# Two conditioned attention layers on eight cores: x ahead of the weights in the head, embedding steps and wide rows later, GpSimd held until xT_lo

## The chip, the cores and the metric

The kernel runs on all 8 cores of one Trainium2 chip. Each core computes 4 of the 32 sequences, with the same program and its own data. The metric is the device time of the slowest core, in microseconds (us).

## What is computed

Two layers on x of shape (32, 128, 512). In layer 0, attention is linear; in layer 1 it is a softmax over scores. Both end in a modulation by a condition (FiLM), SiLU, a product and a residual. Cut to what matters:

```python
def layer0(x, emb, src_mask):          # H = 16 heads of 32
    xn = layernorm(x) * norm_scale + norm_bias
    q, k, v = xn @ Wq + bq, xn @ Wk + bk, xn @ Wv + bv
    k = where(src_mask == 1, -inf, k); v = where(src_mask == 1, 0, v)
    q = softmax(q, over the 32 of a head)
    k = softmax(k, over the 128 positions)
    attn = einsum('bhse,bhsd->bhed', k, v)
    y = einsum('bhtd,bhed->bhte', q, attn)
    scale, shift = split(silu(emb) @ film_emb_W + film_emb_b)
    h = layernorm(y) * (1 + scale) + shift
    return x + silu(h) @ film_out_W + film_out_b

def layer1(x, emb, src_mask):          # the same, but
    att = einsum('bnhl,bmhl->bnmh', q, k) + (1 - mask) * -1e6
    y = einsum('bnmh,bmhl->bnhl', softmax(att, axis=2), v)
```

## The kernel before

**Tiling.** A core's 4 sequences are 2 pairs; a unit u is a pair in a layer (u = 0, 1 in layer 0, u = 2, 3 in layer 1), and s = 0, 1 is the sequence in the pair. The 512 channels are C = 4 chunks of 128. Every fp32 product is formed as three products in a shorter format: the operand is split in an upper part (`w_hi`, `xT_hi`, `u_hi`, a cast) and a remainder (`w_lo`, `xT_lo`, a subtraction), and hi x hi, hi x lo and lo x hi are summed in PSUM.

**Names.** PE is TensorE, ACT ScalarE, DVE VectorE, POOL GpSimd, SP SyncE. Weights come as 32 pieces of 512 KB in the order of `PIECES`: layer 0's K, Q, V in two halves each (0 to 5), eight embedding pieces (6 to 13), its output weight OW (14, 15), then layer 1's K, Q, V (16 to 21), embedding (22 to 29) and OW (30, 31). They pass through a ring `raw` of 4 slots: piece i is loaded only when piece i - 4 has been used (`piece_used`). A weight piece is used when its remainder is formed: on DVE for layer 0's K and Q (`lower_weight`), on GpSimd for the others (`lower`, two subtractions of 128x512 a piece). An embedding piece is used when `embed` has multiplied it.

**Order.** Each engine has its instructions in an order written out by hand at the end of its block; semaphores tie them. SP's queue (lines 351 to 375) issues x of the first pair, pieces 0 to 3, x of the second pair (line 359) and the bias rows `wide` (line 360, 1 MB after the broadcast), then the pieces in order, with `spread_k(0)` between pieces 25 and 26.

**Head.** DVE takes the statistics of x and norms it, PE turns it (`turn_x`, into `bank_t`), `x_scale` scales it with columns from `cols` (ACT two chunks, DVE two), `x_upper` and `x_parts` form `xT_hi` and `xT_lo`. Before this ACT casts K's two weight halves (`upper(0, KW, ...)`), and DVE forms the first remainder. PE fills its time with 18 and 6 products of `ident` (`keep_warm`; one product is two records). K of unit 0 goes column block by column block (`k0`, `by_columns`): four blocks f of 256 columns into `bank_a`, 13 products each with the bias. `k_shift` takes the maximum over positions and subtracts it, 512 columns at a time.

**Layer 0 further on.** Q and V follow by rows (`q0`, `v_rows`), with steps of the embedding product (`embed(0, k)`, into `bank_t`) between them; `turn_embedding` turns its sum, DVE forms the modulation from it (`film_of`). GpSimd waits for `film_done` before it forms OW's remainders, then comes `y_root`, which releases the norm of y.

**Into layer 1.** After `out_add(0, 1)` unit 2's x is normed, turned and split (`x_scale(2)`, `x_parts(2)`; DVE lines 1206 to 1211). At that time GpSimd forms the remainders of layer 1's Q and V (lines 477 to 480), then `y_root(1, 0)`, `y_root(1, 1)`, `bias_res(2)`, `v_mask`. PE does `k1(0, 0)`, whose last four products of a block need `xT_lo`, then attention of unit 1, `k1(0, 1)`, `q1(0, 0)`, `embed(1, 0)`, `embed(1, 2)` and `turn_y(1, ...)`.

Of the kernel before, what the change touches and what calls it, by code (L numbers as in the profile page):

```python
# [27 lines left out]
P = 128  # L28
# [41 lines left out]
WARM_START, WARM_TURNED = 18, 6  # L70
# [28 lines left out]
def build():  # L99
# [14 lines left out]
    with ExitStack() as ctx:  # L114
# [124 lines left out]


# [80 lines left out]
        def _(sp):  # L321
# [24 lines left out]
            def store(u):  # L346
                for s in range(2):
# [12 lines left out]
            sp.dma_start(wide[:].rearrange("p n d -> p (n d)"),  # L360
                         wide_dram.rearrange("(a n) d -> a (n d)", a=1).broadcast_to([P, 4 * D])).then_inc(wide_in, 16)
# [16 lines left out]
        def _(pool):  # L378
# [97 lines left out]
            root(2, 1)  # L476
            lower(1, QW, 0)
# [23 lines left out]
        def _(act):  # L501
# [37 lines left out]
            def k_expose(p, h):  # L539
                act.wait_ge(k_shifted, 2 * p + h + 1)  # L540
                nc.scalar.activation(k_exp[:, 2 * h:2 * h + 2], k_exp[:, 2 * h:2 * h + 2], ACT.Exp).then_inc(k_exped, 1)
# [114 lines left out]
            upper(0, VW, 1)  # L656
            k_expose(0, 0)
# [88 lines left out]
        def _(pe):  # L746
# [34 lines left out]
            def lower_rows(out, m, s, lhs_lo, row=False):  # L781
# [3 lines left out]
                if row:  # L785
                    pe.wait_ge(picks_cleared, 4)
                    pe.wait_ge(rows_done, 2)
                    last = nc.tensor.matmul(out, pick_q[0:P // 2], rows[0:P // 2, 0, :], start=False, stop=True)
                return last

# [6 lines left out]
            def by_columns(bank, m, f, stop, first_of=None):  # L797
# [8 lines left out]
                if first_of == 0:  # L806

                    for c in range(C):
                        term(w_hi, xT_hi, c, start=(c == 0))
                    pe.wait_ge(xlo_done, 2)  # L810
                    for c in range(C):
                        term(w_hi, xT_lo, c)
                    weights_ready(pe, 0, KW)
                    for c in range(C):
                        last = term(w_lo, xT_hi, c, stop=(stop and c == C - 1))
                    return out, last
# [8 lines left out]

            def k0(p, h):
                if h == 0:
                    need(pe, qT_done, p)
                if p == 0 and h == 0:
                    pe.wait_ge(w_upper, UPPERS.index(PLACE["w", 0, KW, 1]) + 1)  # L830
                for f in (2 * h, 2 * h + 1):
                    out, _ = by_columns(bank_a, KW, f, False, p if f == 0 else None)
                    if p == 0 and f == 0:
                        pe.wait_ge(rows_cleared, 3)
                        pe.wait_ge(rows_done, 1)
                        pe.wait_ge(mask_rows_done, 1)

                    last = nc.tensor.matmul(out, rows[:, 1, f * P:(f + 1) * P], mask_rows[:, p * PT:(p + 1) * PT],
                                            start=False, stop=True)
# [113 lines left out]
            def embed(n, k):  # L953
# [266 lines left out]

# [396 lines left out]
```

## Time and profile before

| | us |
|---|---|
| median of 3 runs | 188.9 (187.79 to 189.64) |
| profiled execution, its own time | 188.32 |
| its span, slowest core (5) | 186.8 |
| the other cores | 184.6 to 186.7 |
| PE busy | 173.4 (93%) |
| DVE, ACT, POOL busy | 120.5, 85.3, 70.1 |

The span is from the first to the last instruction of a core. Engine times are shares of core 5's span; an engine that is busy need not be the one that sets the end, which the chain of waits tells. The clock that the throttle granted to PE is 1.00 at its full level and 0.50 at its lower one. A matmul's record includes its way through the array, so that records overlap; the pace is the distance between starts.

### The profile page before, as it was taken

How to read it: one execution, taken by the hardware profiler on the slowest of the kernel's cores; microseconds unless marked ns; L12 is line 12 of the kernel's file. 1: busy time of each engine (PE TensorE's matmuls, PEld its weight loads, DVE VectorE, ACT ScalarE, POOL GpSimd, SP SyncE). 2: the span in 40 equal slices, each digit the busy share in tenths (PEclk: the TensorE clock that was granted, in tenths of full speed). 3: DMA queues.
4: the chain of work that ended last, by engine and by line, in shares of the span. 5: the costliest groups of instructions: out<-in, count | busy, mean ns of one | idle time of the engine just before them, and what ended most of it. 6: DMA issues, size and time to landing. Idle time of an engine off the chain costs nothing.

```text
span 186.8 us, 3600 instructions; the slowest of 8 cores (184.6 to 186.8 us)
## 1 busy us (share of the span) xinstructions
PE 173.4 (93%) x1096; PEld 142.9 (76%) x1096; DVE 120.5 (65%) x274; ACT 85.3 (46%) x130; POOL 70.1 (38%) x104
## 2 busy tenths in 40 slices
PE   5937999999999999859999999999999999999893
PEld 5936976677996788759978667788999757789681
DVE  4649899755588896695559477803137897024781
ACT  4669838145667464911435022756323500534350
POOL 7500097940579445992530320207543111001100
PEclk9995799999999999988999999999999999999999
DMA  4999858666851600346169793000004280100012
GB/s 134 267 290 288 240 175 254 172 225 206 247 152 76 219 7 0 111 130 212 32 143 315 198 188 143 4 0 0 4 0 110 48 172 12 56 4 2 0 58 112
DMA packets 12477, 23.37 MB, mean 125 GB/s; under 512 B 1189, under 2 KB 7333, under 8 KB 12330
## 3 DMA queue, kind: packets, MB, share of 16 engines
q1 hardware_dynamic: 12168, 23.09, 42.7%
q8 instruction: 9, 0.15, 0.3%
q10 hardware_dynamic: 290, 0.05, 0.2%
q14 instruction: 10, 0.08, 0.1%
HBM read 18.94 MB, written 1.05 MB: 107 GB/s over the span
## 4 chain that ended last, share of the span: by engine, by line
PE 73%; DVE 9%; issue 6%; DMA 5%; ACT 3%; POOL 1%; SPq 1%; DVEq 0%; POOLq 0%; ACTq 0%
PE bank_a L804 14%; PE bank_b L804 6%; DMA raw<-stream 5%; PE bank_t L966 4%; PE bank_b L779 4%; PE bank_y L1059 4%; PE bank_a L779 3%; PE bank_b L1034 3%; PE bank_a L1034 3%; PE bank_t L1059 3%; PE bank_y L912 2%; PE bank_y L945 2%; PE bank_b L784 2%; PE bank_a L784 1%; PE bank_y L904 1%
## 5 line engine op out<-in xcount | busy, mean ns | idle before, releaser
L425 POOL TENSOR_TENSOR w_lo<-raw,w_hi 128x512 fp32r<-128x512 f32 x24 | 31.6, 1347 | 32.2 <-ACT w_hi L509 22.5
L804 PE MATMUL bank_a<-xT_hi,w_hi 128*128 128x256 f32 x64 | 18.0, 317 | 4.1 <-ACT xT_hi L537 3.8
L509 ACT CAST w_hi<-raw 128x1024 fp32r<-128x1024 f32 x16 | 16.3, 1044 | 8.6 <-DMA raw<-stream 7.1
L804 PE MATMUL bank_a<-xT_hi,w_lo 128*128 128x256 f32 x64 | 17.5, 310 | 0.0
L804 PEld LDWEIGHTS bank_a<-xT_hi,w_hi 128*128 128x128 f32 x64 | 13.4, 215 | 4.4 <-issue 4.4
L431 POOL TENSOR_TENSOR v<-v,cols_sb 128x512 f32<-128x512 f32 x4 | 4.5, 1116 | 29.0 <-DVE v L1259 29.0
L804 PE MATMUL bank_a<-xT_lo,w_hi 128*128 128x256 f32 x64 | 11.6, 308 | 2.3 <-DVE xT_lo L1211 2.2
L804 PEld LDWEIGHTS bank_a<-xT_hi,w_lo 128*128 128x128 f32 x64 | 13.5, 216 | 0.2 <-issue 0.2
L1338 DVE TENSOR_SCALAR yz<-bank_y,film 128x128 f32<-128x128 f32 x28 | 9.5, 404 | 5.4 <-PE bank_y L912 5.2
L804 PEld LDWEIGHTS bank_a<-xT_lo,w_hi 128*128 128x128 f32 x64 | 9.9, 215 | 2.7 <-issue 2.7
L394 POOL TENSOR_TENSOR y_rstd<-y_moments,eps 128x1 f32<-128x1 f32 x8 | 1.6, 194 | 26.9 <-DVE y_moments L1324 26.9
L617 ACT ACTIVATE prob<-bank_a,score_off 128x512 f32<-128x512 f32 x8 | 5.4, 687 | 13.6 <-PE bank_a L1038 13.6
L1312 DVE RECIPROCAL y_sum<-bank_y 128x16 f32<-128x16 f32 (+1 forms) x5 | 1.2, 236 | 14.8 <-PE bank_y L1059 13.4
L411 POOL TENSOR_TENSOR res<-res,wide_rows 128x512 f32<-128x512 f32 x8 | 10.5, 1340 | 0.0
L1275 DVE SCALAR_TENSOR_TENSOR kT<-bank_a,cols_sb,kT 128x256 fp32r<-128x256 f32 x8 | 3.5, 480 | 10.8 <-ACT kT L597 10.8
L750 PE MATMUL bank_a<-ident 128*128 128x128 f32 x48 | 8.3, 351 | 1.9 <-POOL ident L441 1.9
L779 PE MATMUL bank_a<-w_hi,xT_hi 128*128 128x512 f32 x24 | 9.8, 407 | 0.0
L750 PEld LDWEIGHTS bank_a<-ident 128*128 128x128 f32 x48 | 8.0, 263 | 1.9 <-issue 1.9
L779 PE MATMUL bank_a<-w_lo,xT_hi 128*128 128x512 f32 x24 | 9.4, 392 | 0.0
L591 ACT CAST u_hi<-yz 128x512 fp32r<-128x512 f32 (+1 forms) x10 | 5.3, 535 | 8.0 <-DVE yz L1347 8.0
L585 ACT ACTIVATE z_tanh<-yz 128x512 f32<-128x512 f32 (+1 forms) x10 | 5.4, 545 | 7.4 <-DVE yz L1338 7.3
L1059 PE MATMUL bank_y<-v,prob 128*128 128x99 f32 x64 | 8.7, 279 | 0.0
(210 smaller groups left out, 477.2 us busy)
## 6 DMA issues: line engine op xcount, KB each, us to landing
raw<-stream SPq DMA_DIRECT2D x32, 512.0 KB, 6.5
q_wide<-qT SPq DMA_DIRECT2D x8, 256.0 KB, 5.5
wide_rows<-wide SPq DMA_DIRECT2D x1, 1024.0 KB, 15.4
k_wide<-kT SPq DMA_DIRECT2D x8, 128.0 KB, 2.9
out<-res SPq DMA_DIRECT2D x4, 256.0 KB, 2.0
res<-x SPq DMA_DIRECT2D x2, 256.0 KB, 3.5
res<-x SPq DMA_DIRECT2D x1, 512.0 KB, 12.5
cols_sb<-cols ACTq DMA_DIRECT2D x1, 46.0 KB, 8.7
```

Source lines behind the costliest of these rows:

```text
L411: nc.gpsimd.tensor_tensor(out=res[:, pair(u), s], in0=res[:, pair(u), s], in1=wide[:, n], op=ALU.add).then_inc(res_biased, 1)
L425: nc.gpsimd.tensor_tensor(out=w_lo[:, m, 2 * h + j], in0=raw[:, slot_of(i), j * D:(j + 1) * D], in1=w_hi[:, m, 2 * h + j].bitcast(F32), op ...
L509: nc.scalar.copy(w_hi[:, m, 2 * h:2 * h + 2].rearrange("p c d -> p (c d)"), raw[:, slot_of(i)]).then_inc(w_upper, 1)
L585: nc.scalar.activation(z_tanh[:, s, at], z[:, s, at], ACT.Tanh).then_inc(tanh_done, 1)
L750: nc.tensor.matmul(bank_a[:, 1, 0:P], ident[:], ident[:], start=True, stop=True)
L779: nc.tensor.matmul(out, lhs_hi(c, s), w[:, m, c, :], start=(c == 0 and w is w_hi), stop=False)
L784: last = nc.tensor.matmul(out, lhs_lo(c, s), w_hi[:, m, c, :], start=False, stop=(not row and c == C - 1))
L804: return nc.tensor.matmul(out, w[:, m, c, f * P:(f + 1) * P], x[:, c].rearrange("p s t -> p (s t)"), start=start, stop=stop)
L966: last = nc.tensor.matmul(bank_t[tile * DH:(tile + 1) * DH, 0], cond_pad[:, k + j, :], raw[:, slot_of(pieces[j]), h * D:(h + 1) * D], star ...
L1034: nc.tensor.matmul(bank, kT[:, ks, c, s, :], q_wide[:, qs, c, s].rearrange("p h t -> p (h t)"), start=(k == 0), stop=False)
L1059: last = nc.tensor.matmul(bank[:, c // 2, k * V1:(k + WIDE) * V1], prob[:, n % 4, h, :], v1[:, s, c * HC + h:c * HC + h + WIDE, :].rearran ...
L1338: last = nc.vector.tensor_scalar(z[:, s, c], z_bank(u, s, c), film[:, layer(u), 0, c, n:n + 1], film[:, layer(u), 1, c, n:n + 1], ALU.mult ...
```

## The change

- ACT and DVE scale and split x of unit 0 before they cast K's weight and form its remainders. The first bias row (`rows_parts(0)`, `rows_upper(0)`) comes after Q's.
- `WARM_TURNED` goes from 6 to 10 products.
- K of unit 0 (`k0_first`) puts its four blocks into four half banks, `bank_a` and `bank_t`. All hi x hi products of the first weight half come first, then those of the second, then the products with `xT_lo`, and those with `w_lo` last. DVE reads it block by block (`k_shift_first`), with two maxima and two subtractions of 256 columns for each half.
- The first Q and V row products (`first_rows`) ask for `w_lo` last.
- PE's order in layer 0: `embed(0, 0)` after both `q0`, `embed(0, 2)` after both `v_rows`, `embed(0, 6)` after `v_times_k`, `turn_embedding(0)` after `k0(1, 0)`. `embed(0, 0)` waits for `k_shifted`, as `bank_t` holds K.
- The load of `wide` leaves SP's queue and is issued by ACT after V's casts.
- GpSimd waits for `xlo_done` 6 (both parts of unit 2's `xT_lo`) before layer 1's Q and V remainders.

```diff
-WARM_START, WARM_TURNED = 18, 6
+WARM_START, WARM_TURNED = 18, 10
+        def k_bank(f):
+            return (bank_a, bank_t)[f % 2][:, f // 2, 0:PT]
+        def k_count(p, h):
+            return 2 * (h + 1) if p == 0 else 4 + h + 1
...
             sp.dma_start(res[:, 1], x_dram[1]).then_inc(x_in[1], 16)
-            sp.dma_start(wide[:].rearrange("p n d -> p (n d)"),
-                         wide_dram.rearrange("(a n) d -> a (n d)", a=1).broadcast_to([P, 4 * D])).then_inc(wide_in, 16)
...
             root(2, 0)
             root(2, 1)
+            pool.wait_ge(xlo_done, 6)
             lower(1, QW, 0)
...
-            upper(0, KW, 0)
-            upper(0, KW, 1)
             act.wait_ge(cols_in, 16)
             x_scale(0)
             x_upper(0)
+            upper(0, KW, 0)
+            upper(0, KW, 1)
             rows_upper(1)
-            rows_upper(0)
             upper(0, QW, 0)
             upper(0, QW, 1)
+            rows_upper(0)
...
             upper(0, VW, 0)
             upper(0, VW, 1)
+            act.dma_start(wide[:].rearrange("p n d -> p (n d)"),
+                          wide_dram.rearrange("(a n) d -> a (n d)", a=1).broadcast_to([P, 4 * D])).then_inc(wide_in, 16)
...
+            def first_rows(out, m, s, lhs_hi, lhs_lo, row=False):
+                pe.wait_ge(w_upper, UPPERS.index(PLACE["w", 0, m, 1]) + 1)
+                for c in range(C):
+                    nc.tensor.matmul(out, lhs_hi(c, s), w_hi[:, m, c, :], start=(c == 0), stop=False)
+                for c in range(C):
+                    nc.tensor.matmul(out, lhs_lo(c, s), w_hi[:, m, c, :], start=False, stop=False)
+                weights_ready(pe, 0, m)
+                for c in range(C):
+                    last = nc.tensor.matmul(out, lhs_hi(c, s), w_lo[:, m, c, :], start=False, stop=(not row and c == C - 1))
...
+            def k0_first():
+                pe.wait_ge(x_scaled_a, 2)
+                pe.wait_ge(x_scaled_v, 2)
+                outs = [k_bank(f) for f in range(C)]
+                def term(w, x, f, c, start=False):
+                    nc.tensor.matmul(outs[f], w[:, KW, c, f * P:(f + 1) * P], x[:, c].rearrange("p s t -> p (s t)"), start=start, stop=False)
+                pe.wait_ge(xhi_a, 1)
+                for h in range(2):
+                    pe.wait_ge(w_upper, UPPERS.index(PLACE["w", 0, KW, h]) + 1)
+                    if h == 1:
+                        pe.wait_ge(xhi_v, 1)
+                    for c in (2 * h, 2 * h + 1):
+                        for f in range(C):
+                            term(w_hi, xT_hi, f, c, start=(c == 0))
+                pe.wait_ge(xlo_done, 2)
+                for f in range(C):
+                    for c in range(C):
+                        term(w_hi, xT_lo, f, c)
+                weights_ready(pe, 0, KW)
+                for f in range(C):
+                    for c in range(C):
+                        term(w_lo, xT_hi, f, c)
+                    if f == 0:
+                        pe.wait_ge(rows_cleared, 3)
+                        pe.wait_ge(rows_done, 1)
+                        pe.wait_ge(mask_rows_done, 1)
+                    last = k_bias(outs[f], 0, f)
+                    if f % 2:
+                        last.then_inc(k_done, 1)
...
             def v_rows(u, s):
                 if layer(u) == 0:
-                    pe.wait_ge(k_shifted, 2 * u + s + 1)
+                    pe.wait_ge(k_shifted, k_count(u, s))
...
                 if n == 0 and k == 0:
                     pe.wait_ge(cond_done, 1)
-                    x_read(0)
+                    pe.wait_ge(k_shifted, k_count(0, 0))
...
             keep_warm(WARM_TURNED)
-            k0(0, 0)
-            k0(0, 1)
+            k0_first()
             q0(0, 0)
+            q0(0, 1)
             embed(0, 0)
-            q0(0, 1)
             v_rows(0, 0)
+            v_rows(0, 1)
             embed(0, 2)
-            v_rows(0, 1)
             turn_x(1, 0)
             turn_x(1, 1)
             turn_k(0)
             embed(0, 4)
             turn_q(0)
-            embed(0, 6)
             v_times_k(0, 0)
             v_times_k(0, 1)
+            embed(0, 6)
+            k0(1, 0)
             turn_embedding(0)
-            k0(1, 0)
...
+            def k_shift_first(h):
+                dve.wait_ge(k_done, h + 1)
+                for j in range(2):
+                    nc.vector.tensor_reduce(k_max[:, 4 * h + 2 * j:4 * h + 2 * j + 2],
+                                            k_bank(2 * h + j).rearrange("p (s t) -> p s t", t=T), AX.X, ALU.max).then_inc(k_maxed, 1)
+                for j in range(2):
+                    dve.wait_ge(k_maxed, 2 * h + j + 1)
+                    nc.vector.tensor_tensor(out=k_exp[:, 2 * h + j], in0=k_bank(2 * h + j).rearrange("p (s t) -> p s t", t=T),
+                                            in1=k_max[:, 4 * h + 2 * j:4 * h + 2 * j + 2].unsqueeze(2).broadcast_to([P, 2, T]),
+                                            op=ALU.subtract).then_inc(k_shifted, 1)
...
             x_norm(0)
-            lower_weight(KW, 0)
             dve.wait_ge(cols_in, 16)
             x_scale(0)
             x_parts(0)
+            lower_weight(KW, 0)
             lower_weight(KW, 1)
             rows_parts(1)
-            rows_parts(0)
             lower_weight(QW, 0)
             lower_weight(QW, 1)
+            rows_parts(0)
             silu_of_condition()
-            k_shift(0, 0)
+            k_shift_first(0)
             masks()
             x_stats(1, 0)
             x_stats(1, 1)
-            k_shift(0, 1)
+            k_shift_first(1)
```

## Rows read from the trace of the kernel before

**Rows 1.** The cores: span, and mean clock granted to PE

```profile
core 5: 186.8 us, clock 0.973
core 6: 184.6 us, clock 0.991
```

**Rows 2.** The chain that ended last, core 5: start us, us, what

```profile
12.96 1.02 ACT xt L516 x2
...
22.81 1.44 PE bank_a L804 x12
24.25 0.12 PE bank_a L838
...
61.75 0.63 DVE yz L1338 x2
```

**Rows 3.** PE in order of time, head; cores 5, 5 and 1: start, us, what [idle before]

```profile
9.52 1.58 PE L750 MATMUL bank_a<-ident 128*128 128x128 f32 x12
14.93 0.55 PE L804 MATMUL bank_a<-xT_hi,w_hi 128*128 128x256 f32 x1 [3.82 <-ACT xT_hi L537]
...
13.84 0.82 PE L804 MATMUL bank_a<-xT_hi,w_hi 128*128 128x256 f32 x4 [1.90 <-ACT xT_hi L537]
```

**Rows 4.** PE in order of time, core 5, from 38 us on

```profile
38.74 0.27 PE L760 MATMUL bank_b<-ident,xt 128*128 128x128 f32 x1
...
57.21 0.33 PE L912 MATMUL bank_y<-ident,yz 128*128 128x128 f32 x1
...
81.69 0.48 PE L804 MATMUL bank_a<-xT_lo,w_hi 128*128 128x256 f32 x2 [2.18 <-DVE xT_lo L1211]
...
92.85 1.92 PE L966 MATMUL bank_t<-raw,cond_pad 128*32 128x512 f32 x16
```

**Rows 5.** Stretches (cores 5, 5, 1, 6): PE busy (records), clock, DMA share, GB/s

```profile
14.00:20.60 6.60, 5.57 (x23) 0.50 0.92 289
81.70:86.00 4.30, 4.30 (x23) 0.60 0.52 172
...
14.60:21.00 6.40, 5.93 (x27) 0.50 0.95 275
...
81.00:84.00 3.00, 2.71 (x23) 1.00 0.50 124
```

**Rows 6.** DMA issues on ACT's and SP's queues in the head, in order of time

```profile
2.12 0.36 ACTq L637 DMA_DIRECT2D cols_sb<-cols  x1
...
5.27 0.78 SPq L360 DMA_DIRECT2D wide_rows<-wide  x1
```

**Rows 7.** DMA issues to landing; pieces issued at 13.13 and at 85.2

```profile
cols_sb<-cols ACTq DMA_DIRECT2D x1, 46.0 KB, 8.7
wide_rows<-wide SPq DMA_DIRECT2D x1, 1024.0 KB, 15.4
...
raw<-stream SPq DMA_DIRECT2D x1, 512.0 KB, 8.8
...
raw<-stream SPq DMA_DIRECT2D x1, 512.0 KB, 3.6
```

**Rows 8.** DVE in order of time, core 5, first 34 us

```profile
16.00 1.22 DVE L1217 TENSOR_TENSOR w_lo<-raw,w_hi 128x1024 fp32r<-128x1024 f32 x1
...
33.02 0.69 DVE L1246 TENSOR_TENSOR q_exp<-bank_b,q_max 128x512 f32<-128x512 f32 x1
```

**Rows 9.** POOL in order of time, core 5, from 48 us on

```profile
49.01 5.02 POOL L425 TENSOR_TENSOR w_lo<-raw,w_hi 128x512 fp32r<-128x512 f32 x4 [9.74 <-DVE film L1384]
...
74.16 11.00 POOL L425 TENSOR_TENSOR w_lo<-raw,w_hi 128x512 fp32r<-128x512 f32 x8
```

**Rows 10.** DVE in order of time, core 5, from 41 us on

```profile
41.48 0.69 DVE L1208 TENSOR_TENSOR xT_lo<-xt,xT_hi 128x512 fp32r<-128x512 f32 x1
44.85 2.42 DVE L1268 COPY attn<-bank_y 32x128 f32<-32x128 f32 x8 [2.08 <-PE bank_y L891]
...
77.21 0.97 DVE L1206 CAST xT_hi<-xt 128x512 fp32r<-128x512 f32 x1
78.10 1.77 DVE L1208 TENSOR_TENSOR xT_lo<-xt,xT_hi 128x512 fp32r<-128x512 f32 x1
```

More of the change, by code:

```diff
@@ L539, in k_expose @@
             def k_expose(p, h):
-                act.wait_ge(k_shifted, 2 * p + h + 1)
+                act.wait_ge(k_shifted, k_count(p, h))
                 nc.scalar.activation(k_exp[:, 2 * h:2 * h + 2], k_exp[:, 2 * h:2 * h + 2], ACT.Exp).then_inc(k_exped, 1)
@@ L785, in lower_rows, with bias_row @@
                 if row:
-                    pe.wait_ge(picks_cleared, 4)
-                    pe.wait_ge(rows_done, 2)
-                    last = nc.tensor.matmul(out, pick_q[0:P // 2], rows[0:P // 2, 0, :], start=False, stop=True)
-                return last
+                    last = bias_row(out)
+                return last
+            def first_rows(out, m, s, lhs_hi, lhs_lo, row=False):
[7 more added lines that the diff above has]
+                    last = nc.tensor.matmul(out, lhs_hi(c, s), w_lo[:, m, c, :], start=False, stop=(not row and c == C - 1))
+                if row:
+                    last = bias_row(out)
+                return last
+            def bias_row(out):
+                pe.wait_ge(picks_cleared, 4)
+                pe.wait_ge(rows_done, 2)
+                return nc.tensor.matmul(out, pick_q[0:P // 2], rows[0:P // 2, 0, :], start=False, stop=True)
             def x_hi(c, s):
@@ L804, in term @@
                     return nc.tensor.matmul(out, w[:, m, c, f * P:(f + 1) * P], x[:, c].rearrange("p s t -> p (s t)"), start=start, stop=stop)
[L806 to L816, printed above, removed]
                 for c in range(C):
@@ L824, in by_columns, with k_bias @@
                 return out, last
+            def k_bias(out, p, f):
+                return nc.tensor.matmul(out, rows[:, 1, f * P:(f + 1) * P], mask_rows[:, p * PT:(p + 1) * PT], start=False, stop=True)
+            def k0_first():
[27 more added lines that the diff above has]
+                        last.then_inc(k_done, 1)
             def k0(p, h):
@@ L828, in k0 @@
                     need(pe, qT_done, p)
-                if p == 0 and h == 0:
-                    pe.wait_ge(w_upper, UPPERS.index(PLACE["w", 0, KW, 1]) + 1)
                 for f in (2 * h, 2 * h + 1):
                     out, _ = by_columns(bank_a, KW, f, False, p if f == 0 else None)
[L833 to L839, printed above, removed]
+                    last = k_bias(out, p, f)
                 last.then_inc(k_done, 1)
             def q0(p, s):
-                if p == 0 and s == 0:
-                    weights_ready(pe, 0, QW)
                 if p == 1 and s == 0:
                     x_read(1)
-                by_rows(bank_b[:, s], QW, s, x_hi, x_lo, row=True).then_inc(q_done, 1)
+                if p == 0 and s == 0:
+                    first_rows(bank_b[:, s], QW, s, x_hi, x_lo, row=True).then_inc(q_done, 1)
+                else:
+                    by_rows(bank_b[:, s], QW, s, x_hi, x_lo, row=True).then_inc(q_done, 1)
             def v_rows(u, s):
                 if layer(u) == 0:
-                    pe.wait_ge(k_shifted, 2 * u + s + 1)
+                    pe.wait_ge(k_shifted, k_count(u, s))
                 else:
                     pe.wait_ge(klo_done, C * pair(u) + 2 * s + 2)
-                if pair(u) == 0 and s == 0:
-                    weights_ready(pe, layer(u), VW)
+                if (u, s) == (0, 0):
+                    first_rows(v_bank(u, s), VW, s, x_hi, x_lo).then_inc(v_done, 1)
+                    return
+                if (u, s) == (2, 0):
+                    weights_ready(pe, 1, VW)
                 if (u, s) == (2, 1):
@@ L1225, in k_shift @@
                 need(dve, k_turned, p)
-                dve.wait_ge(k_maxed, 2 * p + h + 1)
+                dve.wait_ge(k_maxed, k_count(p, h))
                 nc.vector.tensor_tensor(out=k_exp[:, 2 * h:2 * h + 2].rearrange("p c s t -> p (c s) t"), in0=src,
```

## The prediction, made before the changed kernel ran

> **What bounds the kernel now.** I read the cores first [rows 1]: the metric is the slowest of eight, and core 5 (186.8 us) stands 2.2 us behind core 6. That run took 188.32 us, so 1.5 us lie around the span, and it is 0.6 us under the median of 188.9. Then the chain of waits, which is to show where the end is set [rows 2]: ScalarE (ACT) scales x at 12.96, after both casts of K's weight; TensorE (PE) begins K at 14.93 [rows 3], reaches K's last product at 24.25, and is its own bound up to 61.75. There the chain leaves it for VectorE (DVE), which ends in xT_lo; for that the PE waits 2.18 us and starts again at 81.69 [rows 4]. Afterwards it is its own bound again until the second layer's last part. So time is to be had in the head and on the DVE chain of 61 to 82, and any new PE pause between 15 and 140 costs its full length.
>
> The granted clock prices a second thing [rows 5]. Core 5 works at 0.50 (1.2 of 2.4 GHz) from 14.0 to 20.6, after 3.82 us of idle ahead of K [rows 3], and at a mean of 0.60 from 81.7 to 86.0, after the 2.18 us; there that costs 0.4 of 4.3 us, 1.7 us. Core 1 was at 0.50 for 6.4 us after 1.90 us of idle [rows 3, 5]. Core 6 had a similar pause near 79 and kept 1.00 [rows 5].
>
> **x first.** ACT's scaling now waits for cols and for x, no longer for two casts. The load of cols is issued at 2.12 [rows 6] and takes 8.7 us [rows 7]: x_scale starts at 10.95 instead of 12.96. Scaling 1.02 and a cast of 0.6 end at 12.65, K's first weight cast (1.04, as x's cast and the scaling are of the same kind of pass) at 13.65, and with 0.25 to wake K starts at 13.9. The second cast is out at 14.7, when the eight products of the first half are. On DVE xT_lo is done at 14.05, the two remainders at 1.22 each [rows 8] at 16.4 and the bias row at 17.1. The new order of K asks for them only after 32 products, so K has no wait inside.
>
> **Warm-up, K.** Twelve records took 1.58 us [rows 3], so twenty end near 12.0, and core 5 idles 1.9 us instead of 3.8. K's 52 products at 0.12 (twelve in 1.44 [rows 2]) take 6.2 us: K ends at 20.1 instead of 24.2. With a low stretch of 3.4 us (half of core 1's) 1.7 us are lost: 21.8. The idle is that which cost core 1 its clock, core 6 kept it through more; I give the low stretch 0.6. Gain at K's end on this late core: 2.4, or 4.1 at full clock.
>
> **K in half banks.** k_shift's two operations of 512 columns become four of 256, a form that no row shows. Bounds: nothing (half of 0.69 each [rows 8]) and 1.4 us a half (0.69 each). I take 0.2, as 128x256 passes take 0.5 apiece on ACT [rows 2] and DVE's run shorter. What covers it: DVE ends q_shift(0,1) at 33.7 [rows 8], the PE asks for it at 38.74 [rows 4]. New order on DVE: silu done 20.5, k_shift 22.1, masks 22.9, two statistics 24.8, k_shift 26.4, offsets 27.5, then sums, q_shift, sums, q_shift: 32.1. The PE comes to turn_x(1) at 34.6 (full clock) to 36.3: no wait. Even with 2.8 us more there would be almost none. embed(0,0) and v_rows now wait for k_shifted, at 22.1 and 26.4; the PE is there at 26.6 to 28.3 and later. The embedding steps are each moved by one or two blocks of the PE and cost what they cost; they free ring slots later, so SyncE's queue issues pieces 10 and up later too, and the OW casts still come before film_of. I count nothing.
>
> **Wide rows.** Leaving SyncE's queue, they let the VW pieces land sooner, for which nobody waits (ACT clears q_wide until then). On ACT's queue the issue costs at most the 0.78 us it costs now [rows 6], and ACT would wait there for k_shifted. Issued near 24.3, they are wanted by DVE at 34.0. In the crowded head they took 15.4 us, a 512 KB piece at 85 takes 3.6 us [rows 7], two of those 7.2: landed between 31.5 and 39.7. I take the near end, for the loads beside it come one by one: no cost. The far end holds v_read_out by 5.7 us and, past turn_q's slack, the PE by 2.0. The Trainium skill ("SBUF — State Buffer", section "The DMA setup-cost knee") has a fixed cost of about 2 us and then 436 GB/s, which gives an estimate of 4.4 us for 1 MB; by it the sum is the same, and the 15.4 us of the head don't agree with it.
>
> **Where the head's gain shrinks.** turn_embedding moves behind k0(1,0), 26 products or 2.9 us. So film_of ends only 0.7 us earlier than now, at 48.1, with the PE 2.4 us ahead. GpSimd waits for it: OW's four remainders start on film's release and take 5.02 us [rows 9], and queued behind them are y_root(0,0), y_root(0,1) and KW's remainders. y_root releases y_norm, and turn_y(0,0) stands at 57.21 [rows 4]. New: remainders to 53.3, root 1.3, y_norm 0.9, turn_y at 55.7. The PE is there at 54.8 and waits 0.9: of 2.4 us 1.5 survive; of 4.1, by the same way, 3.3. From there the chain through DVE is dense and only shifts.
>
> **GpSimd held.** Alone, xT_lo costs 0.69; beside GpSimd's remainders it costs 1.77 and xT_hi 0.97 [rows 10]. Undisturbed the three take 1.8 us from xT_hi's start, here 4.3: xT_lo comes 2.5 us sooner, and the PE's pause and low clock (2.18 and 1.7) go. The debt: eight remainders that began at 74.16 and took 11.00 us [rows 9] begin only at xT_lo (S). Four undisturbed took 5.02, so 10.0 to 11.0; I take 10.5. Queued behind them on GpSimd are y_root(1,0), y_root(1,1), bias_res(2) and v_mask, and on SyncE's queue the loads of pieces 22 to 25, one for each pair of remainders, then spread_k(0) and piece 26. Piece 25 is issued at S+10.6 and lands 3.6 us later [rows 7], S+14.2. The PE went from 81.69 to embed(1,0) at 92.85 [rows 4] in 11.2 us, less 1.7 for the clock, and waits 0.5 for attn_blocks (2.42 us from S [rows 10]) that had been covered: S+10.1, so embed(1,2) at S+11.1 and a wait of 3.1 us (2.6 to 3.6). y_root(1,1), ready at S+13.1, hides in it. xT_hi's start to the end of embed(1,2): 1.8 + 14.2 + 1.0 = 17.0 us; now 77.21 to 94.77, 17.6. That wait is longer than those that cost the clock, so probably 1.7 more. The hold: 0.6 - 1.7 = 1.1 us lost (between 1.1 gained without low clock and 1.6 lost).
>
> **Sum.** Late core, low clock in the head: 1.5 - 1.1 = 0.4 gained; full clock: 3.3 - 1.1 = 2.2. With 0.6 to 0.4 that is 1.1. An ordinary core reaches K 1 us sooner, idles under 1 us and ends some 2 us lower; where no core is as late, the slowest gains 2 to 3. Over these I take 1.5: 186.8 on the profiled 188.3, and 188.9 - 1.5 = 187.4 on the median.
>
> **Rivals.**
> A, forecast: part of the head's gain is kept, the hold gives back its own. 187.4, from 187.0 to 189.5; chance 0.46.
> B, no low clock: head 3.3 and hold 0.6, 3.9 in all, 185.0 (184.5 with the hold's best, 1.1). For it: the head's idle is under 1 us on most cores, and core 6 kept its clock. Against: cores 5 and 1 lost it at about 2 us. Chance, with all that gains over 1.9 us, 0.38.
> C, the late remainders decide, slower. Piece 25 lands in 8.8 us, as one issued at 13.13 did [rows 7], and GpSimd needs 11.0: 5.7 us more than counted, 188.9 - 1.5 + 5.7 = 193.1. It turns the sign from a PE wait of 4.6 us on. For it: four loads, spread_k and their successors come together. Against: the load at 85 had the same neighbours and took 3.6. Chance 0.09.
> D, wide rows late: 2.0 us, 189.4. The stretch at 25 to 35 is calmer than the head; 0.04.
> E, xT_lo is slow by itself, not by GpSimd: 2.5 us less, 189.9. The 0.69 rows of the same shape speak against; 0.03.
>
> **Numbers.** About 1% (1.9 us) is what a measurement of this kernel can tell from no change. Faster by over 1%: B, 0.38. Slower: C and the edges of A and E, 0.11. The rest, 0.51, is within. The range of 184.5 to 189.9 takes in B, D and E and leaves out C.
>
> **What would show it.** Right: x_scale before K's first weight cast and K from 13 to 20; xT_lo at 0.69; one block of eight remainders after it; a PE wait of 2.5 to 3.6 us at embed(1,2), ended by a raw load, with a lower clock behind it. Wrong: no such wait, a DVE wait for wide_rows, a PE wait at turn_x(1), or K at 0.50 on ordinary cores.

## The result, and the profile after

| | before | after |
|---|---|---|
| median, us | 188.52 (187.79 to 189.64, 4 executions) | 201.22 (201.03 to 203.11, 4 executions) |
| ratio | | 1.066 [1.0587, 1.0733] |
| profiled execution; slowest span (core) | 188.32; 186.8 (5) | 201.37; 199.4 (1) |

12.7 us slower. The forecast was 187.4 us in a range of 184.5 to 189.9, with 0.11 for slower. In the changed kernel some pairs of cores, not always the same ones, keep the full clock from 100 us on and end at 184 to 191 us while the others end at 194 to 201, so pairs are counted below.

The cores first, core: span and mean clock, as in [rows 1].

```profile
core 1: 199.4 us, clock 0.891
core 2: 194.0 us, clock 0.897
core 3: 195.8 us, clock 0.899
```

No core is spared in this execution: the mean clock is 0.89 or 0.90 on all eight, where it was 0.973 and 0.991 on cores 5 and 6 before. The slowest core here, core 1, PE in order of time: start, us, what [idle before <-releaser]. It stands beside core 5 of [rows 3, 4], the slowest before.

```profile
9.18 2.48 PE L759 MATMUL bank_a<-ident 128*128 128x128 f32 x20
12.61 0.35 PE L851 MATMUL bank_a<-xT_hi,w_hi 128*128 128x256 f32 x1 [0.95 <-ACT w_hi L516]
...
41.05 1.06 PE L1013 MATMUL bank_t<-raw,cond_pad 128*32 128x512 f32 x8 [1.84 <-DMA raw<-stream]
...
55.07 0.63 PE L959 MATMUL bank_y<-ident,yz 128*128 128x128 f32 x4 [1.11 <-ACT yz L537]
...
73.19 0.63 PE L769 MATMUL bank_b<-ident,xt 128*128 128x128 f32 x4 [0.53 <-ACT xt L532]
...
93.59 1.93 PE L1013 MATMUL bank_t<-raw,cond_pad 128*32 128x512 f32 x8 [5.04 <-DMA raw<-stream]
...
101.26 0.39 PE L788 MATMUL bank_a<-w_hi,xT_hi 128*128 128x512 f32 x1
101.49 0.39 PE L788 MATMUL bank_a<-w_lo,xT_hi 128*128 128x512 f32 x1
...
117.40 0.43 PE L788 MATMUL bank_t<-w_lo,xT_hi 128*128 128x512 f32 x1
117.66 0.43 PE L788 MATMUL bank_t<-w_hi,xT_hi 128*128 128x512 f32 x1
```

K starts at 12.61 after 0.95 us of idle, and turn_y stands at 55.07, 2.1 us ahead of the 57.21 of [rows 4]. So the head did gain. Between 73.19 and the embedding step there is no idle over 0.3 us: the 2.18 us of [rows 4] are gone, on every core. Then PE waits 5.04 us for a weight piece. After it, products of 512 columns come every 0.23 us (101.26, 101.49), later every 0.26 (117.40, 117.66). Stretches of core 1: from and to, length, then the busy time (and records) of PE, of its weight loads, of DVE, ACT and POOL. The last three numbers are clock, DMA share and GB/s, as in [rows 5].

```profile
2.00:88.00 86.00, 80.67 (x530) 67.71 (x530) 65.71 (x152) 51.15 (x70) 46.57 (x63) 1.00 0.59 178
...
88.00:94.00 6.00, 0.96 (x12) 0.23 (x8) 0.00 (x0) 2.35 (x4) 3.94 (x7) 0.74 0.95 213
94.00:100.00 6.00, 6.00 (x38) 4.54 (x31) 3.31 (x10) 1.15 (x2) 0.00 (x0) 0.69 0.96 309
102.00:150.00 48.00, 48.00 (x290) 39.75 (x289) 20.75 (x52) 15.69 (x27) 13.54 (x20) 0.81 0.20 47
150.00:199.00 49.00, 45.74 (x241) 37.13 (x239) 26.88 (x62) 13.45 (x26) 3.90 (x6) 0.81 0.20 52
```

Full clock to 88, a stretch with part of it at 0.50 around the wait, back to 1.00 for a few microseconds, and from 101.7 to the end a third level, 0.81, with PE busy in every microsecond of 102 to 150. It begins on two cores of a pair almost together: 98.9 and 99.1 on cores 2 and 3, 101.9 and 101.7 on 0 and 1, 101.7 and 101.4 on 4 and 5, 101.0 and 101.2 on 6 and 7. In the profiled execution of before, every core is at 1.00 from 102 to 150.

The Trainium skill ("TensorE: Matmul & The Clock Gate", section "Seeing it yourself") tells of a peak-current limiter that takes a whole die to 13/16 of the clock, 1.95 GHz, once a third core of it runs dense matmuls, and holds that while the load lasts. The level agrees, and so does that it holds to the end. The onset doesn't: before has eight cores dense and at 1.00 here, and what falls is a pair of cores, not a die.

The chain of waits on core 1 (start, us, what), then DVE and GpSimd in order of time, for [rows 2, 9, 10]:

```profile
87.50 5.96 DMA raw<-stream
93.59 1.93 PE bank_t L1013 x8
...
145.65 3.20 PE bank_b L830 x24
```

```profile
75.03 0.43 DVE L1252 CAST xT_hi<-xt 128x512 fp32r<-128x512 f32 x1
75.92 0.69 DVE L1254 TENSOR_TENSOR xT_lo<-xt,xT_hi 128x512 fp32r<-128x512 f32 x1 [0.46 <-ACT xT_hi L544]
...
77.42 10.01 POOL L431 TENSOR_TENSOR w_lo<-raw,w_hi 128x512 fp32r<-128x512 f32 x8 [5.39 <-DVE xT_lo L1257]
```

xT_lo costs 0.69 instead of 1.77, the eight remainders follow it in one block, and the piece issued behind them takes 5.96 us to land, not 3.6 [rows 7].

### The profile page after: what moved, and what is told of

The parts are those of the page before. It is cut to its first block, busy times and chain, and to the rows that moved or that the text cites. A ratio compares the mean times of both kernels' runs of the same rounds, so it can differ in the third digit from the quotient of the medians.

```text
span 199.4 us, 3627 instructions; the slowest of 8 cores (194.0 to 199.4 us)
## 1 busy us (share of the span) xinstructions
PE 183.5 (92%) x1104; PEld 151.2 (76%) x1104; DVE 119.2 (60%) x278; ACT 85.0 (43%) x130; POOL 69.0 (35%) x104
## 4 chain that ended last, share of the span: by engine, by line
PE 63%; DMA 10%; POOL 7%; DVE 6%; issue 6%; ACT 4%; ACTq 1%; POOLq 0%; DVEq 0%; SPq 0%
DMA raw<-stream 6%; POOL w_lo L431 6%; PE bank_a L830 5%; PE bank_b L830 5%; PE bank_y L1106 4%; PE bank_t L1106 4%; DMA cols_sb<-cols 4%; PE bank_t L1013 4%; PE bank_b L1081 3%; PE bank_a L1081 3%; PE bank_a L788 3%; PE bank_y L959 2%; PE bank_y L992 2%; PE bank_t L788 2%; PE bank_a L851 2%
## 5 line engine op out<-in xcount | busy, mean ns | idle before, releaser
L1013 PE MATMUL bank_t<-raw,cond_pad 128*32 128x512 f32 x64 | 9.8, 685 | 6.9 <-DMA raw<-stream 6.9
L830 PE MATMUL bank_a<-xT_hi,w_hi 128*128 128x256 f32 x48 | 12.9, 300 | 0.2 <-issue 0.2
L830 PE MATMUL bank_a<-xT_hi,w_lo 128*128 128x256 f32 x48 | 12.4, 289 | 0.0
L830 PEld LDWEIGHTS bank_a<-xT_hi,w_hi 128*128 128x128 f32 x48 | 9.6, 200 | 1.2 <-issue 1.2
L1106 PE MATMUL bank_y<-v,prob 128*128 128x99 f32 x64 | 10.2, 312 | 0.0
L1332 DVE SCALAR_TENSOR_TENSOR kT<-bank_a,cols_sb,kT 128x256 fp32r<-128x256 f32 x8 | 3.5, 480 | 10.5 <-ACT kT L604 10.5
L1106 PE MATMUL bank_t<-v,prob 128*128 128x99 f32 x64 | 9.7, 309 | 0.0
L830 PEld LDWEIGHTS bank_a<-xT_hi,w_lo 128*128 128x128 f32 x48 | 9.6, 200 | 0.0
L624 ACT ACTIVATE prob<-bank_b,score_off 128x512 f32<-128x512 f32 x8 | 5.5, 687 | 9.0 <-PE bank_b L1085 9.0
L1106 PEld LDWEIGHTS bank_y<-v,prob 128*128 128x128 f32 x64 | 9.2, 223 | 0.0
L537 ACT ACTIVATE yz<-yz,y_shift,y_rstd 128x512 f32<-128x512 f32 x6 | 4.9, 812 | 9.9 <-POOL y_shift L407 9.9
```

The source lines that it names most:

```text
L624: nc.scalar.activation(prob[:, n % 4].rearrange("p h t -> p (h t)"), chunk_bank[n % 4], ACT.Exp, bias=score_off[:, k:k + 1]).then_inc(exp_ ...
L830: return nc.tensor.matmul(out, w[:, m, c, f * P:(f + 1) * P], x[:, c].rearrange("p s t -> p (s t)"), start=start, stop=stop)
L1013: last = nc.tensor.matmul(bank_t[tile * DH:(tile + 1) * DH, 0], cond_pad[:, k + j, :], raw[:, slot_of(pieces[j]), h * D:(h + 1) * D], star ...
L1106: last = nc.tensor.matmul(bank[:, c // 2, k * V1:(k + WIDE) * V1], prob[:, n % 4, h, :], v1[:, s, c * HC + h:c * HC + h + WIDE, :].rearran ...
```

## The experiments

Two theories to begin with. P: TensorE's idle at embed(1, 2), the pause, and its restart bring 0.81. H: the long run at full clock from 2 us on, which the head now allows, uses something up, and the hold is beside the point. In every count a pair is fallen when its mean clock is 0.91 or less. A mean near 0.89 goes with an onset near 100 us; 0.87 and less means an earlier onset, unless 0.50 in the head takes its part, as in `b_hold`. The changed kernel has 15 of 20 pairs fallen in five executions, all with means of 0.89 to 0.91.

**One part at a time.** `a_nohold`: the changed kernel without the hold.

```diff
-            pool.wait_ge(xlo_done, 6)
```

> The changed kernel with the one line taken out that holds GpSimd until xT_lo. Theory P (the 3 to 5.5 us pause of TensorE at embed(1,2), which falls on all cores within a few us, is what the later granted clock of 0.81 follows from): no pause, clock back at 1.00 after about 100 us, 185 to 187 us. Theory H (the full clock kept from 2 to 88 us, without the low stretch in the head, is what the 0.81 follows from): still 0.81 from about 95 us on, some 198 to 201 us.

187.2 us, 0.9967 [0.9931, 1.0003], none of 40 pairs fallen. The hold makes the whole loss, and all the rest of the change together is worth 0.3%, some 0.6 us, not clear of nothing. PE in order of time on its slowest core, 6, its chain of waits, and DVE:

```profile
33.32 1.06 PE L1012 MATMUL bank_t<-raw,cond_pad 128*32 128x512 f32 x8 [1.24 <-DMA raw<-stream]
41.30 1.06 PE L1012 MATMUL bank_t<-raw,cond_pad 128*32 128x512 f32 x8 [1.21 <-DMA raw<-stream]
55.31 0.63 PE L958 MATMUL bank_y<-ident,yz 128*128 128x128 f32 x4 [1.12 <-ACT yz L536]
...
79.75 0.71 PE L829 MATMUL bank_a<-xT_lo,w_hi 128*128 128x256 f32 x4 [2.18 <-DVE xT_lo L1256]
```

```profile
23.57 2.71 POOL w_lo L431 x2
...
26.34 6.84 DMA raw<-stream
...
34.90 6.26 DMA raw<-stream
```

```profile
76.16 1.77 DVE L1253 TENSOR_TENSOR xT_lo<-xt,xT_hi 128x512 fp32r<-128x512 f32 x1
77.86 1.75 DVE L1256 TENSOR_TENSOR xT_lo<-xt,xT_hi 128x512 fp32r<-128x512 f32 x1
```

Of the head's gain 2.45 us go to two embedding steps that now wait for their pieces, and 1.12 to turn_y. The first of these pieces is issued when GpSimd has formed a remainder (26.3), the second behind the embedding step at 33.32. Both take over 6 us to land, and PE now comes before them.

`b_hold`: the kernel before with the hold alone.

```diff
+            pool.wait_ge(xlo_done, 6)
             lower(1, QW, 0)
```

> The kernel before with only the hold of GpSimd added. Theory P: the pause at embed(1,2) is there, so 0.81 follows, 198 us or more. Theory H: the head still has its low stretch, so no 0.81; the hold's own account by the prediction is a loss of 1.1 us (1.1 gained to 1.6 lost), with piece 25 landing in 6.0 instead of 3.6 us a loss of 3: 189 to 192 us.

203.1 us (202.82 to 203.47), 14 of 16 pairs fallen. Its profile has the low stretch of the head on seven of eight cores, so no run at full clock from 2 us on is needed. The same piece in the chain of core 0:

```profile
88.11 5.94 DMA raw<-stream
```

`b_warm18`: the kernel before with 18 instead of 6 turned warm-up products, as the lines show. `a_warm0`: the changed kernel with `WARM_TURNED` 0 instead of 10.

```diff
-WARM_START, WARM_TURNED = 18, 6
+WARM_START, WARM_TURNED = 18, 18
```

> The kernel before with 18 instead of 6 warm-up products after x is turned, so that TensorE has under 2 us of idle ahead of K and mostly keeps its clock there. Nothing else changes; the short pause at 80 us with its low stretch stays. Theory P: no 0.81, 186 to 188 us, as the low stretch in the head (1.7 to 3.3 us) goes. Theory H: 0.81 in at least some executions, up to 200 us.

> The changed kernel with no warm-up product after x is turned: TensorE idles about 3.5 us ahead of K and should fall to 0.50 there, which costs 1.7 us. Theory P: the pause at embed(1,2) stays, so 0.81 stays, some 201 us. Theory H: the low stretch in the head is back and the 0.81 goes, 188 to 191 us.

`b_warm18`: 188.35 us, 1.0018 [0.9993, 1.0043], no low stretch in the head and none of 40 pairs fallen. `a_warm0`: 202.51 us (201.05 to 208.98), 14 of 20 pairs fallen (two of them early, means of 0.81), with 2.6 to 3.9 us of idle ahead of K and a low stretch there on five of eight cores. H falls from both sides.

`b_warm18` also shows what the low stretch of [rows 5] was worth. Without it turn_x(1) stands at 36.8 to 37.5 us from core to core (before: 37.0 to 38.7), but turn_y at 55.3 to 57.5 (before: 55.4 to 57.2). PE now waits for embedding pieces on every core, where before only two cores did. Core 2, its slowest:

```profile
26.25 1.07 PE L966 MATMUL bank_t<-raw,cond_pad 128*32 128x512 f32 x8 [0.97 <-DMA raw<-stream]
...
42.88 1.07 PE L966 MATMUL bank_t<-raw,cond_pad 128*32 128x512 f32 x8 [1.55 <-DMA raw<-stream]
```

So the stretch had a price in the head, some 1 us between the latest cores, but the loads took it back before 57 us, as they take back part of the head's gain in `a_nohold`.

**The wait at embed(1, 2).** `a_fill16`: the changed kernel, hold and all, with products into a bank that is free.

```diff
             embed(1, 0)
+            for _ in range(16):
+                nc.tensor.matmul(bank_y[:, 0, 0:P], ident[:], ident[:], start=True, stop=True)
             embed(1, 2)
```

> The changed kernel, hold included, with 16 products of ident (some 3.7 us at full clock, results unused) between embed(1, 0) and embed(1, 2), where TensorE waited 3 to 5.5 us for piece 25. Nothing gets sooner by it. Theory P (the idle of TensorE is what brings first the 0.50 and then the 0.81): neither comes, 185.5 to 188 us. Rival R (the hold does it by another way, such as remainders, DMA and products falling together after it): 0.81 stays, 199 us or more.

193.1 us, 1.0235 [1.0181, 1.029]; none of 16 pairs fallen, no stretch at 0.50 at this place. The products take 3.84 us, so PE still idles, up to 2.90 us. I had expected 185.5 to 188: the clock came as expected, the loads did not. PE on core 7:

```profile
95.95 1.06 PE L1013 MATMUL bank_t<-raw,cond_pad 128*32 128x512 f32 x8 [2.90 <-DMA raw<-stream]
```

The piece for this step, and the stretch:

```profile
88.23 7.59 DMA raw<-stream
```

```profile
102.00:150.00 48.00, 48.00 (x327) 39.86 (x326) 26.32 (x67) 18.61 (x32) 13.60 (x20) 1.00 0.24 58
```

327 records in 48 us instead of 290 to 300. By the ratios the hold still costs 1.0235 - 0.9967 = 2.7%, 5.0 us, without any fall of the clock, and the clock 1.066 - 1.0235 = 4.3%, 8.0 us. But that takes `a_fill16` for the changed kernel with its clock kept up, and the traces don't bear it out. Its cores come to embed(1, 0), ahead of this edit, at 88.1 us in the mean, those of the changed kernel at 86.3. And the piece took 7.59 us to land here, on core 1 of the changed kernel 5.96. The traces give a surer split, at the start of embed(1, 2):

| | start of embed(1, 2), slowest core (mean of eight), us | from there to the end, all cores, us |
|---|---|---|
| before | 93.9 (92.6) | 92.9 to 93.0 |
| `a_nohold` | 92.1 (90.4) | 92.9 to 93.4 |
| `a_fill16` | 97.0 (94.4) | 93.2 to 93.4 |
| changed kernel | 93.6 (91.3) | 105.1 to 106.2 |
| `a_again` | 93.8 (92.2) | 103.9 to 106.7 |
| `b_hold` | 95.7 (93.7) | 104.9 to 106.6 |

(Where PE doesn't wait, embed(1, 2) is taken to start 1.0 us behind embed(1, 0).) Between `a_nohold` and the changed kernel the slowest core's span grows from 185.2 to 199.4 us. Of these 14.2 us, 1.5 lie ahead of embed(1, 2): the late piece, less what the hold gains at xT_lo. The other 12.7 lie behind it, and as every run at full clock takes 93 us there, they are the clock, the stretch at 0.50 included.

`a_pause`: no hold, but PE waits at the same place for seven tiny powers on GpSimd.

```diff
-            pool.wait_ge(xlo_done, 6)
...
             bias_res(2)
+            for i in range(7):
+                nc.gpsimd.tensor_tensor(out=scratch[:, i:i + 1], in0=eps[:, 0:1], in1=power[:, 0:1], op=ALU.pow).then_inc(pause, 1)
...
+            pe.wait_ge(pause, 7)
             embed(1, 2)
```

> The changed kernel without the hold, but with seven small GpSimd operations behind bias_res(2), for whose last one TensorE waits between embed(1, 0) and embed(1, 2): about 4 us of idle at the place, with everything else as without the hold. Theory P: 0.81 from about 100 us on, 199 us or more. Rival R: no 0.81, 187.2 plus 4 for the pause plus 1.7 for the low stretch, some 193 us.

An idle of 4.5 to 5.6 us, 94.6 to 96.1 us from embed(1, 2) to the end with a stretch at 0.50 but no 0.81 on any core, and 196.3 and 197.3 us where no pair fell (1.0418 [1.0344, 1.0492]). Only 3 of 20 pairs fell, one in each of the other three executions (204.7 to 205.4 us), one of them with a mean of 0.88, the others with 0.86 and 0.84. P as I had put it falls too: the pause alone rarely does it.

`a_order`: hold kept, embed(1, 2) behind q1(0, 1), turn_y(1, ...) and v_rows(2, 0).

```diff
-            embed(1, 2)
+            q1(0, 1)
             turn_y(1, 0)
             turn_y(1, 1)
-            q1(0, 1)
             v_rows(2, 0)
+            embed(1, 2)
```

> The changed kernel, hold included, with embed(1, 2) moved behind q1(0, 1), turn_y(1) and v_rows(2, 0), some 7 us of work that waits for none of the late remainders. Theory P: the wait of 3 to 5.5 us goes, with it both low clocks; the 2.2 us pause at 80 is gone as well, so the hold pays its 2.2 us and often 1.7: 183.5 to 186 us. Rival R: 0.81 stays, 197 us or more.

Five of ten executions had no fallen pair: 186.84 to 188.56 us, 0.9936 [0.9895, 0.9978]. In the other five (198.0 to 204.2 us) 6 of 20 pairs fell, with means of 0.82 to 0.87. By the arithmetic of the levels ((1 - 0.87) / 0.19 of 197 us, some 135 us before the end) even the highest fell near 60 us, ahead of the hold. By this estimate it is another event than the fall near 100 us. The kernel before shows such falls too, in 2 of 66 executions (204.6 and 206.0 us).

**What else is in the hold.** `a_again` (the changed kernel once more), `n_order` (as `a_order`, without the hold) and two more below ran together on another chip.

> The changed kernel as it is, beside the three below on one chip, since the first profile of it and the runs with the idle filled or moved come from different jobs. If the granted clock of 0.81 belongs to the kernel: 199 to 203 us, 0.81 on at least five of every eight cores from about 100 us, a wait of TensorE for a weight piece (raw) of 3 to 6 us at embed(1, 2). If the chip decides: 187 to 194 us with most cores at 1.00 to the end.

> The changed kernel without the hold, embed(1, 2) moved behind q1(0, 1), turn_y(1, *) and v_rows(2, 0). With the hold this order stayed at 1.00 in five of ten runs and had one or two pairs of cores at about 0.81 in the other five. If the hold itself (the eight remainders of GpSimd run beside dense products, no pause of TensorE at 80 us) helps to bring 0.81 on: all runs at 1.00, 186 to 188 us, ratio 0.990 to 0.998. If the order of the embedding steps is what brought it: again one or two pairs at 0.81 in a third to a half of the runs (196 to 204 us), the others 186 to 188.

`a_again`: 201.39 us, 1.0651 [1.0581, 1.0721], 10 of 16 pairs fallen, so the fall belongs to the kernel and not to one chip. `n_order`: 188.03 us, 0.9963 [0.993, 0.9996], none of 40; whether the hold or the chip makes it differ from `a_order` in the early falls isn't shown. Core 2 of `a_again` shows the pair best: it is at 1.00 through its own wait, its neighbour 3 at 0.50, and from 101.5 both are at 0.81. Core 2, its wait and two stretches:

```profile
91.73 1.06 PE L1013 MATMUL bank_t<-raw,cond_pad 128*32 128x512 f32 x8 [2.56 <-DMA raw<-stream]
```

```profile
92.00:96.00 4.00, 4.00 (x36) 3.27 (x29) 2.50 (x8) 0.87 (x2) 1.07 (x1) 1.00 0.83 229
...
102.00:150.00 48.00, 48.00 (x300) 40.41 (x300) 21.87 (x56) 16.73 (x28) 12.89 (x20) 0.81 0.22 55
```

and core 3:

```profile
92.00:96.00 4.00, 3.84 (x17) 2.20 (x18) 0.74 (x3) 0.00 (x0) 0.00 (x0) 0.50 0.81 255
```

`a_late`: the hold one weight later, so that four remainders wait and not eight.

```diff
-            pool.wait_ge(xlo_done, 6)
             lower(1, QW, 0)
             lower(1, QW, 1)
+            pool.wait_ge(xlo_done, 6)
             lower(1, VW, 0)
```

> The changed kernel with the hold one weight later: the four remainders of the query weight are formed before it, only the four of the value weight wait for xT_lo. If length of TensorE's idle at embed(1, 2) decides (piece 25's buffer comes free at most 2 us later than without the hold): idle there under 2.2 us, no 0.81, 186.5 to 189 us, ratio 0.99 to 1.00. If any hold at this place does it: 196 to 203 us with some pairs at 0.81. xT_lo's second half is formed beside GpSimd again (about 1.8 us instead of 0.7) unless the four remainders are done by 77 us.

186.57 us, 0.9896 [0.9859, 0.9934], none of 16 pairs fallen. GpSimd on its slowest core:

```profile
73.99 5.17 POOL L431 TENSOR_TENSOR w_lo<-raw,w_hi 128x512 fp32r<-128x512 f32 x4
80.52 5.00 POOL L431 TENSOR_TENSOR w_lo<-raw,w_hi 128x512 fp32r<-128x512 f32 x4 [1.36 <-DVE xT_lo L1257]
```

Half of xT_lo is still slow (1.78), half fast (0.68), PE idles 1.12 us instead of 2.18 there, and no embedding step from 84 to 102 us waits on any core. The gain halves. The debt halves too, and half of it is small enough that the pieces land before PE asks for them.

Two things still differ between the full hold (39 of 52 pairs in the changed kernel, `a_again` and `b_hold`) and the pause made by hand: PE's idle at xT_lo, and eight late remainders. `l_pause` is `a_late` with the seven powers of `a_pause`; `h_80` is the changed kernel with the idle at xT_lo put back:

```diff
             pool.wait_ge(xlo_done, 6)
+            for i in range(3):
+                nc.gpsimd.tensor_tensor(out=scratch[:, i:i + 1], in0=eps[:, 0:1], in1=power[:, 0:1], op=ALU.pow).then_inc(pause, 1)
...
                     pe.wait_ge(xlo_done, 2 * first_of + 2)
+                    if first_of == 2:
+                        pe.wait_ge(pause, 3)
```

> The kernel with the hold one weight later, plus seven powers of one column on GpSimd behind bias_res(2), for which TensorE waits at embed(1, 2): an idle of some 4 to 6 us at the place where the changed kernel has it, without late remainders of the query weight and without the 2.2 us idle at 80 us. The same pause in the kernel without a hold brought 0.81 in 3 of 20 pairs of cores. If what protects there is the idle at 80 us: here 0.81 in over half of the pairs, 200 to 205 us. If it is the full hold (eight remainders after 77 us) that adds: about one pair in seven again, 192 to 196 us for executions with none. A pause that did nothing would give 190 to 192 us in all of them.

> The changed kernel with its full hold, and three powers of one column on GpSimd right behind the hold's wait, for which the first xT_lo products of k1(0, 0) wait: TensorE's idle at 80 us is back at 2.0 to 2.8 us (0 to 1.1 in the changed kernel), the eight remainders are later by some 2 us, TensorE too, so its idle at embed(1, 2) stays at 3 to 6 us. If the idle at 80 us is what protects: 0.81 in at most one pair in four, executions at 192 to 196 us. If the hold's remainders or the idle at embed(1, 2) alone decide: 0.81 in most pairs, 202 to 206 us, as the changed kernel plus 1.5 to 2.5 us.

`l_pause`: an idle of 5.0 us on every core and 2 of 16 pairs fallen; 192.82 to 194.16 us without. Core 1:

```profile
81.31 0.71 PE L834 MATMUL bank_a<-xT_lo,w_hi 128*128 128x256 f32 x4 [1.12 <-DVE xT_lo L1262]
...
97.56 1.93 PE L1017 MATMUL bank_t<-raw,cond_pad 128*32 128x512 f32 x8 [5.03 <-POOL scratch L494]
```

By my expectation that result spoke for the remainders. But it had taken the idle at xT_lo for gone, and 1.12 us of it were left; that so little suffices was read after the result.

`h_80`: 2 of 24 pairs fallen, one of them early (mean 0.84), and a single core at 0.96, whose execution took 198.76 us; 193.59 to 193.77 us in the other three. Its core 5, PE in order of time and a stretch:

```profile
79.10 0.71 PE L834 MATMUL bank_a<-xT_lo,w_hi 128*128 128x256 f32 x4 [1.83 <-POOL scratch L487]
...
96.03 1.94 PE L1019 MATMUL bank_t<-raw,cond_pad 128*32 128x512 f32 x8 [6.24 <-DMA raw<-stream]
```

```profile
102.00:150.00 48.00, 48.00 (x334) 40.06 (x333) 25.97 (x66) 18.14 (x31) 13.60 (x20) 1.00 0.27 68
```

With the same late remainders and on this core an even longer wait (1.9 to 6.2 from core to core), 1.83 us of idle at 79 keep nearly all pairs up, as its expectation had it. So the late remainders are not it. Nor is the stretch at 0.50: in the profiled executions of `l_pause` and `h_80` every core has one behind the pause, and none goes to 0.81. The 0.81 near 100 us comes on most pairs only where two things meet: no idle at xT_lo, and then the full idle at embed(1, 2). Where products shortened that idle to between none and 2.90 us (`a_fill16`) no pair fell, though in the changed kernel cores 2 and 3 fell with 3.00 and 2.81. That this is the condition is shown by counts; by what way it acts is not shown.

**Where the head's gain goes, and the best version.** `n_root`: without the hold, y_root(0, 0) between the halves of OW's remainders. `l_root`: the same edit on `a_late`.

```diff
             lower(0, OW, 0)
-            lower(0, OW, 1)
             y_root(0, 0)
+            lower(0, OW, 1)
             y_root(0, 1)
```

> The changed kernel without the hold, and GpSimd's order root-first in the first layer: y_root(0, 0) between the two halves of the output weight's remainders instead of behind both. Asks where the head's 2 us went. If they wait at this chain: the first turn_y's wait of 1.1 us goes, the median falls by 0.5 to 1.1 us against the one without the hold (187.2, 0.997 of before), so ratio 0.990 to 0.995. If the loads of the second layer take it back anyway (embed waiting for raw): turn_y's wait goes and the waits for raw grow by as much, ratio 0.996 to 1.000. Granted clock 1.00 to the end on every core in either.

> The two edits that each came out ahead, together: the hold one weight later (0.9896 of before alone, 186.6 us) and y_root(0, 0) between the halves of the output weight's remainders (0.9934 alone, 187.2 us). If their gains are on the same path one behind the other (turn_y's 1.1 us at 55 us, then xT_lo's 1.1 us at 78 us): 185.0 to 186.0 us, ratio 0.981 to 0.988, turn_y's wait gone. If the second layer's weight pieces set the pace from 85 us on: as the later hold alone, 186.3 to 186.9 us, and waits for raw of over 0.5 us come back at embed(1, 2). Granted clock 1.00 to the end on every core in either.

`n_root`: 187.22 us, 0.9934 [0.9894, 0.9974], which its interval doesn't tell from `a_nohold`. turn_y's 1.12 us are gone, and on four of eight cores half of it comes back at turn_x(2, 1), where the idle is 1.12 instead of 0.53; core 0:

```profile
53.90 0.66 PE L957 MATMUL bank_y<-ident,yz 128*128 128x128 f32 x4
...
72.65 0.63 PE L767 MATMUL bank_b<-ident,xt 128*128 128x128 f32 x4 [1.12 <-ACT xt L530]
```

`l_root`: 185.21 us (184.43 to 186.32) beside 188.9, 0.9812 [0.9768, 0.9857], none of 24 pairs fallen. It is 1.9% faster than the kernel before, with the interval clear of none, and beats the changed one.

## Why the prediction was wrong, point by point

- **x first, warm-up.** Held, and a little better. On core 1 cols took 7.5 us (forecast 8.7), K started at 12.61 (13.9), the idle ahead of it was 0.95 us (1.9). The low stretch in the head, to which I gave 0.6, came on no core. Its price of 1.7 us was too high at the end: `b_warm18`, without it, is at 1.0018, as the loads take its gain back. Two small slips stand in the working: 2.12 and 8.7 make 10.8, not 10.95, and half of core 1's 6.4 us is 3.2, not 3.4.
- **K in half banks.** Held, and cheaper than the 0.2 I took: the passes of 128x256 take 0.41 to 0.42 us and overlap in part, so that a half runs from 19.10 to 20.51, 1.41 us. The two of 128x512 before ran from 21.37 to 22.85, 1.48 us. PE didn't wait at turn_x(1).
- **Wide rows.** Held: they landed in 7.6 us on core 1 (near end 7.2, the estimate of 4.4 too low) and v_read_out never waited.
- **"The embedding steps are each moved ... and cost what they cost ... I count nothing."** Missed. The step at 41.05 waits 1.84 us for its piece on core 1, and two steps wait 2.45 us on core 6 of `a_nohold`. PE comes sooner by the head's gain. The pieces are issued 26 and 35 us in, when a slot comes free, and take 6.84 and 6.26 us to land.
- **The gate at film_of and y_root.** Held: turn_y waits 1.11 us (0.9).
- With these the change without the hold was to gain 1.5 us on a late core with a low stretch and 3.3 without, and no core had the stretch. It gained 0.6 us (0.9967); the 2.45 us at the embedding steps are most of what is missing.
- **The hold's gain.** Held: xT_lo 0.69 us, PE's 2.18 us gone.
- **The hold's debt.** The step "Piece 25 is issued at S+10.6 and lands 3.6 us later" was mis-sized. The eight remainders took 10.01 us (10.5), but the landing 5.96 (3.6), which stood in rival C in a harsher form (8.8). The wait was 2.8 to 5.5 us from core to core, 5.04 on core 1 (3.1). Less what the hold gains, embed(1, 2) starts 1.5 us later on the slowest core than without it (`b_hold` beside before: 1.8), where the forecast was 0.6 gained.
- **The step that failed:** "That wait is longer than those that cost the clock, so probably 1.7 more." I priced the clock after the wait by the one stretch of [rows 5], as something that passes. A stretch at 0.50 did come, for 3.4 to 6.8 us; it is worth 1.6 to 3.1 us by `a_pause`, where 93 us became 94.6 to 96.1. But then came 0.81 to the end, and no term and no rival held it: together 12.7 us instead of 1.7. The price of 0.81 by rows agrees: 24 products of 256 columns take 3.20 us in the changed kernel's chain (above) and 2.88 in that of `a_nohold` (below), so the 97 us from 102 on hold what would take 87 at full clock, an estimate of 10 us.
- The parts, by the slowest core of each profiled execution: -1.6 us without the hold (186.8 to 185.2), +1.5 by the late piece, +12.7 by the clock, 12.6 in all beside 12.7 of the medians. By the medians the first part is -0.6; single executions differ by about 1 us.
- The miss is not chance: the same kernel gave 1.0651 on another chip (`a_again`).

The row of `a_nohold`'s chain on core 6:

```profile
136.38 2.88 PE bank_b L829 x24
```

What stays open: why a restart after an unbroken run brings 0.81 and one after a broken run mostly doesn't, and what the few early falls of `a_order` and of the kernel before come from. No trace here shows one of these.

## What to carry to other kernels

Work held back on one engine is a debt on every queue behind it: follow it to the next transfer that the bottleneck needs, with the landing time that it has in the crowd it will meet, not a calm row's. Half the hold (four remainders) had half the gain and no debt in front of a wait. The same goes for time gained at the front: it is worth only as much as the loads behind it let through. And a clock that steps down need not come back: price a new pause in a program on all cores by what the rest of the kernel costs at the lower level too, and test it in several executions, counting cores.

## What the runs showed of the hardware

- A third level of TensorE's clock, 0.81, shared by pairs of cores (0 and 1, 2 and 3, 4 and 5, 6 and 7) and held to the end of the kernel. One core of `h_80` (mean 0.96) lost time without its neighbour, which no trace here explains. Eight dense cores alone don't bring it: none of 40 pairs in `a_nohold`, `b_warm18`, `n_root` and `n_order` each.
- What takes 93 us at full clock took 104 to 107 with a stretch at 0.50 and then 0.81. At 0.81 products came 1.11 times as slowly (3.20 to 2.88 us), not 1 / 0.81 = 1.23 times, so the pace at full level can't be set by this clock alone.
- A core can stay at 1.00 through its own 2.56 us of idle and still go to 0.81 with its neighbour (`a_again`, core 2).
- With an idle of 1.1 to 1.8 us some 15 us ahead of a longer one this fall is rare: 4 of 40 pairs (`l_pause`, `h_80`), and 3 of 20 with 2.18 us (`a_pause`). Without it 39 of 52 fell, and 14 of 20 in `a_warm0`. These counts hold the few early falls too.
- The 512 KB piece issued near 85 to 88 us landed in 3.6 us before [rows 7], in 3.5 to 6.6 behind the hold (the changed kernel and `a_again`) and in up to 7.59 in `a_fill16`.
